# ScalarE takes part of two norms and of the picks; weight split and attention slots move

### Which function is being tuned?

```python
xn = layernorm(x)
s = attn0(xn)     # 16 heads, top-8 of the scores, heads mixed before and after
g = silu(ffn0(xn))  # gate, top 2 of 8 experts: silu((xn W1+b1)*(xn W3+b3)) W2+b2, then Wf
x = x + s * g
xn = layernorm(x)
# attn1: one head; channels attend to channels
h = layernorm(xn) * norm_w + norm_b
q, k, v = split(h @ qkv_w.T + qkv_b)
w = softmax(einsum('ncq,nck->nqk', q, k * scale), axis=2)
s = einsum('nqk,nck->ncq', w, v).reshape(B, L, D) @ proj_w.T + proj_b + xn
g = silu(ffn1(xn))  # router, top 2 of 8 experts of fixed capacity: relu(buf W1+b1) W2+b2
x = x + s * g
```

### Which lines change?

- The norm of x for rows 4 to 7 goes from VectorE to ScalarE (scale and bias of an activation), in ScalarE's queue ahead of the copies of turned rows 0 to 3.
- W1 and W3 are loaded whole, after the folds, into space that x takes afterwards. ScalarE takes the high parts behind its other setup copies, VectorE the low ones in place of GpSimd. The load of x waits for them.
- ScalarE norms the second attention's input and scales the first pick of each token, both of which VectorE did.
- Three slots instead of four stand in a unit of the second half, and picks and gates sit at other slots.

```diff
@@ SyncE
-            for e in range(2):
-                for i, w in enumerate((W1, W3)):
-                    sp.dma_start(raw13[:, e, i * HID0:(i + 1) * HID0], w[e]).then_inc(raw_in[e], 16)
...
-            for e in range(2, E0):
-                sp.wait_ge(w13_split, e - 1)
-                for i, w in enumerate((W1, W3)):
-                    sp.dma_start(raw13[:, e % 2, i * HID0:(i + 1) * HID0], w[e]).then_inc(raw_in[e % 2], 16)
             sp.wait_ge(chunk_read.sem, chunk_read.at(0, 8 * HC))
             sp.wait_ge(su_pe, R_COPIED)
+            for i, w in enumerate((W1, W3)):
+                sp.dma_start(raw13[:, :, i * HID0:(i + 1) * HID0], w.rearrange("e c h -> c e h")).then_inc(raw_in, 16)
...
+            sp.wait_ge(w13_split, E0)
             sp.dma_start(x1_all.rearrange("p b (t c) -> p (b t) c", c=C), x.rearrange("b (t p) c -> p (b t) c", p=P)
                          ).then_inc(x1_in, 16)
@@ GpSimd
-            for e in range(E0):
-                pool.wait_ge(w13_high, e + 1)
-                pool.tensor_tensor(w13_hl[:, e, 1, :], raw13[:, e % 2, :], w13_hl[:, e, 0, :], ALU.subtract
-                                   ).then_inc(w13_split, 1)
@@ ScalarE
+            def normal0(r):
+                act.wait_ge(nbias0_ready, 1)
+                for t in range(r * NT, (r + 1) * NT):
+                    xb = xn_all[:, r, (t % NT) * C:(t % NT + 1) * C]
+                    ins = act.activation(xb, xb, ACT.Identity, bias=nbias0[:, t - BLOCKS // 2:t - BLOCKS // 2 + 1],
+                                         scale=rstd[:, t:t + 1])
+                ins.then_inc(xn0b_ready, 1)
             for r in range(B):
+                if r < B // 2:
+                    normal0(r + B // 2)
                 act.wait_ge(xn0T_ps, r + 1)
...
-                for e in range((0, 3)[i], (3, E0)[i]):
-                    high13(e)
...
+            act.wait_ge(raw_in, 32)
+            for e in range(E0):
+                act.activation(w13_hl[:, e, 0, :], raw13[:, e, :], ACT.Copy).then_inc(w13_high, 1)
...
+                if i % 8 == 5 and i // 8 + 1 < B:
+                    hnorm(i // 8 + 1)
                 if i in TAKE_Z:
+                    half_z(TAKE_Z[i])
                     tanh_z(TAKE_Z[i])
+            def hnorm(r):
+                if r >= 2:
+                    act.wait_ge(hT_ps.sem, r - 1)
+                for t in range(NT):
+                    ins = act.activation(hn[r % 2][:, t, :], xn_all[:, r, t * C:(t + 1) * C], ACT.Identity,
+                                         bias=nbias1[:, r, t:t + 1], scale=rstd1[:, r, t:t + 1])
+                ins.then_inc(hn_ready.sem, 1)
+            def half_z(r):
+                act.wait_ge(taken[r % 3].sem, 16 * PICKS * (r // 3 + 1))
+                if r >= 2:
+                    act.wait_ge(out_ready.sem, r - 1)
+                for t in range(NT):
+                    ins = act.activation(z[r % 2][:, t * C:(t + 1) * C], y_pick[r % 3][:, 0, t, :], ACT.Copy,
+                                         scale=p_pick[:, r, t:t + 1])
+                ins.then_inc(z_half.sem, 1)
@@ VectorE
-            for t in range(BLOCKS):
+            for t in range(BLOCKS // 2):
...
             scale_chunks(4, wo_sb, post_col)
+            for e in range(E0):
+                dve.wait_ge(w13_high, e + 1)
+                dve.tensor_tensor(w13_hl[:, e, 1, :], raw13[:, e, :], w13_hl[:, e, 0, :], ALU.subtract).then_inc(w13_split, 1)
...
             def biased(r):
+                dve.wait_ge(hn_ready.sem, r + 1)
...
-                for t in range(NT):
-                    dve.tensor_scalar(z[r % 2][:, t * C:(t + 1) * C], got[:, 0, t, :], p_pick[:, r, t:t + 1], None, ALU.mult)
-                dve.drain()
+                dve.wait_ge(z_half.sem, r + 1)
@@ the slots, on every engine that has them
-        TAKE_Z = {16: 0, 24: 1, 32: 2, 36: 3, 44: 4, 52: 5, 60: 6, SLOTS_C: 7}
-        GATES = {18: 0, 26: 1, 34: 2, 38: 3, 46: 4, 54: 5, 62: 6, SLOTS_C + 1: 7}
+        TAKE_Z = {6: 0, 10: 1, 15: 2, 23: 3, 37: 4, 47: 5, 55: 6, SLOTS_C: 7}
+        GATES = {14: 0, 22: 1, 30: 2, 38: 3, 46: 4, 54: 5, 62: 6, SLOTS_C + 1: 7}
...
-                slot = 4 * (n - E1)
+                slot = 3 * (n - E1)
...
-            for i in range(4 * E1, SLOTS_C):
+            for i in range(3 * E1, SLOTS_C):
```

More of the change, by code:

```diff
@@ L235, in build @@
         y0_sb = [wv_flat[:, i * T:(i + 1) * T] for i in range(2)]
-        raw13 = attn[:, 0:2 * T].rearrange("p (i n) -> p i n", i=2)
+        raw13 = arena[:, 0:4096].rearrange("p (e n) -> p e n", e=E0)
+        nbias0 = sb("nbias0", [P, BLOCKS // 2])
         xn0T = [xnT[:, :], facc[:, :, :].rearrange("p t c -> p (t c)")]
@@ L252, in build @@
         cw = sb("cw", [P, 2, C])
+        nbias1 = sb("nbias1", [P, B, NT])
         cwT = sb("cwT", [P, 2, C])
@@ L283, in build @@
         x_in = [sem(f"x_in{i}") for i in range(2)]
-        raw_in = [sem(f"raw_in{i}") for i in range(2)]
+        raw_in = sem("raw_in")
+        nbias0_ready = sem("nbias0_ready")
+        xn0b_ready = sem("xn0b_ready")
         biases_in = sem("biases_in")
@@ L398, in build @@
         hn_ready = sig0("hn_ready")
+        nbias1_ready = sem("nbias1_ready")
+        z_half = sig0("z_half")
         hT_ps = sig0("hT_ps")
@@ L913, in _ @@
                 act.activation(xn0T[r % 2], (tr, sa)[r % 2][:, :], ACT.Copy).then_inc(xn0T_ready, 1)
-            def high13(e):
-                act.wait_ge(raw_in[e % 2], 32 * (e // 2 + 1))
-                act.activation(w13_hl[:, e, 0, :], raw13[:, e % 2, :], ACT.Copy).then_inc(w13_high, 1)
             for i in range(2):
@@ L1137, in _ @@
                     evacuate_c(slot + 2)
-                    evacuate_c(slot + 3)
                 if n == 1:
@@ L1142, in _ @@
                     act.activation(xn_all[:, B - 1, :], flat(xn1), ACT.Copy).then_inc(xn1_kept.sem, 16)
-            for i in range(4 * E1, SLOTS_C):
+                if n == E1 - 1:
+                    act.wait_ge(nbias1_ready, 1)
+                    act.wait_ge(xn1_kept.sem, xn1_kept.at(B, 0))
+                    hnorm(0)
+            for i in range(3 * E1, SLOTS_C):
                 evacuate_c(i)
+            half_z(B - 1)
             tanh_z(B - 1)
@@ L1164, in _ @@
                 dve.tensor_scalar(veps[:, half], mv[:, half, 1], EPS, None, ALU.add).then_inc(var0_ready, 1)
-            for t in range(BLOCKS):
-                if t % 16 == 0:
-                    dve.wait_ge(rstd0_ready, t // 16 + 1)
+            for t in range(BLOCKS // 2):
+                if t == 0:
+                    dve.wait_ge(rstd0_ready, 1)
+                if t == 2 * NT:
+                    dve.wait_ge(rstd0_ready, 2)
+                    dve.scalar_tensor_tensor(out=nbias0[:, :], in0=mv[:, BLOCKS // 2:BLOCKS, 0], scalar=-1.0,
+                                             in1=rstd[:, BLOCKS // 2:BLOCKS], op0=ALU.mult, op1=ALU.mult
+                                             ).then_inc(nbias0_ready, 1)
                 xb = xn_all[:, t // NT, (t % NT) * C:(t % NT + 1) * C]
@@ L1507, in y_of @@
                                   c2_b[:, n % E1, :].unsqueeze(1).to_broadcast([P, 3, C]), ALU.add).then_inc(y_ready.sem, 1)
[L1509 to L1512, removed]
-                for t in range(NT):
-                    ins = dve.tensor_scalar(hn[r % 2][:, t, :], xn_all[:, r, t * C:(t + 1) * C], mv1[:, r, t, 0:1],
-                                            rstd1[:, r, t:t + 1], ALU.subtract, ALU.mult)
-                ins.then_inc(hn_ready.sem, 1)
             def biased(r):
+                dve.wait_ge(hn_ready.sem, r + 1)
                 x = xn_all[:, r, :].rearrange("p (t c) -> p t c", t=NT)
@@ L1569, in evacuate_c @@
                     dve.tensor_tensor(xn_all[:, r, :], c_bank(i), xn_all[:, r, :], ALU.add).then_inc(s1_ready.sem, 1)
-                if i % 8 == 5 and i // 8 + 1 < B:
-                    hnorm(i // 8 + 1)
                 if name == "v":
@@ L1613, in _ @@
                     y_of(n - 1)
-                if n >= E1:
-                    evacuate_c(slot + 3)
                 if n == E1 - 1:
-                    dve.wait_ge(xn1_kept.sem, xn1_kept.at(B, 0))
-                    hnorm(0)
+                    dve.wait_ge(rstd1_ready.sem, rstd1_ready.at(B, 0))
+                    dve.scalar_tensor_tensor(out=nbias1[:, :, :], in0=mv1[:, :, :, 0], scalar=-1.0, in1=rstd1[:, :, :],
+                                             op0=ALU.mult, op1=ALU.mult).then_inc(nbias1_ready, 1)
             y_of(UNITS_E - 1)
-            for i in range(4 * E1, SLOTS_C):
+            for i in range(3 * E1, SLOTS_C):
                 evacuate_c(i)
@@ L1648, in _ @@
                 if r < B:
-                    pe.wait_ge(xn0_ready, r + 1)
+                    pe.wait_ge(*((xn0_ready, r + 1) if r < B // 2 else (xn0b_ready, r + 1 - B // 2)))
                     if r >= 2:
@@ L2047, in _ @@
                     down(n - 1, 2)
-                if n >= E1:
-                    c_slot(slot + 3)
                 if n == 1:
```

### What does the profiler show before the change?

How to read it: one execution, slowest core, us unless ns; L and a number is a source line. 1 busy time by engine, 2 the same in 40 slices (tenths; PEclk the granted TensorE clock), 3 DMA queues, 4 the chain that set the end, 5 groups by cost and what they waited for, 6 DMA issues and landing times.

```text
span 1625.5 us, 32996 instructions
## 1 busy us (share of the span) xinstructions
PE 1404.4 (86%) x10065; PEld 1210.1 (74%) x10065; DVE 1123.1 (69%) x3665; ACT 775.2 (48%) x1609; POOL 907.5 (56%) x1778
## 2 busy tenths in 40 slices
PE   4197599699999999999999999999999999895825
PEld 4144477589889888888988988888888888774723
DVE  5672366467878878878878887887886877543635
ACT  1100244346656666656665665665665665321211
POOL 3487377646545655565574574565556677243260
PEclk9998699889999999999999999999999999997967
DMA  7413222230000000000000000000000000121220
GB/s 240 147 39 121 77 74 80 85 99 10 3 16 10 8 13 14 8 16 13 10 16 11 10 11 9 18 6 15 14 8 10 20 10 10 33 70 44 64 56 20
DMA packets 67197, 62.53 MB, mean 38 GB/s; under 512 B 10841, under 2 KB 53956, under 8 KB 67027
## 3 DMA queue, kind: packets, MB, share of 16 engines
q1 hardware_dynamic: 58834, 45.22, 9.2%
q0 software_dynamic: 8192, 15.23, 3.3%
HBM read 32.88 MB, written 25.17 MB: 36 GB/s over the span
## 4 chain that ended last, share of the span: by engine, by line
PE 61%; DVE 13%; issue 7%; POOL 6%; another core or an unknown queue 5%; ACT 3%; DMA 2%; POOLq 1%; DVEq 1%; SPq 1%; ACTq 0%
PE sa L1806 14%; PE sc L1784 11%; PE mb L1813 10%; PE tr L1795 7%; PE sc L1636 4%; DVE kept L1353 3%; DVE top L1343 2%; PE sc L1734 2%; PE mb L1974 2%; POOL attn L810 2%; PE sc L1786 2%; PE tr L1642 1%; PE sa L1847 1%; PE sc L1962 1%
## 5 line engine op out<-in xcount | busy, mean ns | idle before, releaser
L810 POOL TENSOR_SCALAR attn<-kept,rden 128x128 f32<-128x128 f32 (+3 forms) x512 | 288.0, 563 | 404.7 <-DVE rden L1357 309.0
L1806 PE MATMUL sa<-wv,attnT 128*128 128x128 f32 x2560 | 382.2, 280 | 11.1 <-ACT wv L979 10.2
L1343 DVE MAX8 top<-sc 128x8 f32<-128x144 f32 (+3 forms) x512 | 263.2, 514 | 175.2 <-PE sc L1786 172.9
L1784 PE MATMUL sc<-k_hl,x_hl 128*128 128x272 f32 (+3 forms) x1920 | 366.4, 310 | 1.5 <-issue 1.5
L1806 PEld LDWEIGHTS sa<-wv,attnT 128*128 128x128 f32 x2560 | 326.7, 192 | 39.5 <-ACT wv L979 39.0
L1003 ACT ACTIVATE attnT<-tr 128x128 f32<-128x128 f32 (+3 forms) x512 | 224.1, 438 | 268.5 <-PE tr L1795 257.1
L997 ACT ACTIVATE ex<-sc,nmax 128x144 f32<-128x144 f32 (+3 forms) x512 | 277.1, 541 | 88.7 <-DVE nmax L1345 80.7
L1784 PEld LDWEIGHTS sc<-k_hl,x_hl 128*128 128x128 f32 x1920 | 283.1, 191 | 14.1 <-issue 2.2
L1353 DVE SCALAR_TENSOR_TENSOR kept<-sc,top,ex 128x144 f32<-128x144 f32 (+3 forms) x512 | 289.5, 565 | 1.9 <-issue 1.1
L1795 PE MATMUL tr<-ident,attn 128*128 128x128 f32 x1280 | 228.9, 277 | 26.6 <-POOL attn L810 24.0
L1795 PEld LDWEIGHTS tr<-ident,attn 128*128 128x128 f32 x1280 | 139.5, 142 | 35.3 <-POOL attn L810 31.9
(11 more groups left out here) (315 smaller groups left out, 1986.6 us busy)
## 6 DMA issues: line engine op xcount, KB each, us to landing
x_slots<-sg SPq DMA_DIRECT2D x1, 4608.0 KB, 18.2
y_pick<-x_slots SPq DMA_DIRECT2D x18, 256.0 KB, 3.1
y_slots<-wv SPq DMA_DIRECT2D x18, 256.0 KB, 2.4
x_slots<-sg SPq DMA_DIRECT2D x1, 2560.0 KB, 24.0
attn<-L_ffn_W SPq DMA_DIRECT2D x16, 128.0 KB, 3.8
fb<-L_ffn_b SPq DMA_DIRECT2D x2, 1024.0 KB
xn_xn<-arena SPq DMA_DIRECT2D x8, 256.0 KB, 2.3
fb<-L_ffn_W SPq DMA_DIRECT2D x8, 256.0 KB, 5.7
```

The costliest lines, as they stand in the source:

```text
L810: pool.tensor_scalar(dst, src[:, NM:NM + P * (t + 1)], rden[:, t:t + 1], 1.0, ALU.mult, ALU.mult).then_inc(attn_ready.sem, 1)
L1343: dve.max(top8[:, t, :], src).then_inc(top_done.sem, 1)
L1784: pe.matmul(dst[:, lo:hi], x_hl[:, a, t * P:(t + 1) * P], k_hl[:, m, k, lo:hi], start=(i == 0), stop=(i == 2 and hi < w), skip_group_check ...
L1806: ins = pe.matmul(sa[:, t * C:(t + 1) * C], src[:, j * P:(j + 1) * P], wv[:, j, k, :], start=False, stop=False, skip_group_check=True)
```

### How long did it take before?

| | |
|---|---|
| median of three executions | 1627.53 us |
| the profiled execution | 1627.25 us, span 1625.5 us |
| busy, PE / DVE / POOL / ACT | 86% / 69% / 56% / 48% |
| chain that ended last | PE 61%, DVE 13%, issue 7%, POOL 6%, another core or an unknown queue 5% |
| DMA traffic in the first fortieth of the span | 240 GB/s |
| setup, second expert half with the tail | 0 to 180 us, 1437 to 1625.5 us |

### What was expected?

The prediction took the chain to order the work in the setup up to the first expert group and in the second attention behind the second expert half. It summed 1627 + 10 (setup) - 2 (second half) = 1635 us, range 1612 to 1649.

### Faster or slower?

New time over old: 1.0142, so slower.

The changed kernel takes 1652.03 us, median of ten executions, against 1626.74 us for the kernel before beside it: 1.0142 of its time, 95% interval 1.0115 to 1.017, so 25 us by the medians. One of its ten executions took 2076.90 us at a granted TensorE clock of 0.646, where the other nine have 0.940 to 0.946; the ratio leaves it out. The forecast was 1635 in a range of 1612 to 1649.

What follows compares the result with a forecast made beforehand.

Steps and rivals of the forecast that it cites:

- The weights' leaving brings routing and scatter 7 us forward.: Setup, front: with the weight copies gone, VectorE's 7.85 us wait for ScalarE's exponential falls away; routing and scatter 7 us earlier.
- The load of x holds back the first group's rows, so TensorE starts 10 us later, near 191.: Setup, back: x's 2 MB load, 9 us, goes ahead of the first group's rows on one queue; TensorE starts 10 us later.
- The units gain 7 to 8 us, as each loses a slot of about 1 us and the picks cost nothing net.: Second expert half: each unit loses one slot of about 1 us of TensorE work; units gain some 7 to 8 us.
- Eight more slots lengthen the tail by 14 us, VectorE's lighter load gives 8 back: net 6.: Tail: eight slots move in, +14 us; norms and half the picks leave VectorE, some 8 us over five rows; loses 6.
- The range's top, 1649 us,: Whole kernel: slow end of the forecast range, 1612 to 1649 us around 1635; slower by over 0.5% had chance 0.45.

### Why was the prediction wrong?

**The main cause of the slowdown** is where the second attention's slots and picks now stand in the second expert half. With only these moved in the kernel before, it took 1649.49 us against 1627.65, 1.0124; with only these put back in the changed kernel, 1622.02, 0.9965. The changed kernel is 1.0142. The number of slots and the places of the picks moved together in both runs. Of the loss behind unit 7, the largest single piece that a run of its own shows is row 3's eight gathers: they follow the first 24 with no more than the usual 0.30 us between two gathers, and the compute engines stand until a long burst is over. Holding just these eight back shortened the stretch of the units from 100.0 to 88.5 us and the time from 1652.03 to 1644.46 us.

The prediction's steps, one by one:

- *The weights' leaving brings routing and scatter 7 us forward.* Right in kind, too small: the first scatter moved from 77.29 to 66.84 us, 10.45. VectorE's wait for the exponential fell from 7.85 to 0.38 us. Not two but six of VectorE's operations sped up, by 4.9 us together and not 2; one comparison fell from 2.13 to 1.23. Before, GpSimd was splitting weights beside each of the six.
- *The load of x holds back the first group's rows, so TensorE starts 10 us later, near 191.* The mechanism was right, the size was not: the rows waited 10.3 us (173.68 to 183.99), but everything ahead came earlier than reckoned, and the turn slipped from 180.24 to 183.99, +3.75. ScalarE's last copy ended 11.5 us earlier and not 7, as did GpSimd's last scatter (159.64 us against 170.78, 11.1). With x behind the first two group loads the turn came at 173.41, so the order of the loads cost more than the setup lost as a whole. That fits the Trainium skill, DMA: Bandwidth & Descriptors, section "Queues, rings and completion order": on each DMA engine the descriptors of a ring are consumed in ring order. The trace agrees: with the order swapped the turn moved by 10.6 us, some 1.5 of which came from work ahead that ended earlier in that execution.
- *The units gain 7 to 8 us, as each loses a slot of about 1 us and the picks cost nothing net.* This is the step that failed. From unit 7's output to unit 15's it took 100.0 us instead of 85.2. The prediction had named both the early pick and row 3's gathers at once, and priced neither. The wait of 7.9 us at the first pick showed no cost of its own: with the picks of rows 0 to 3 moved later the units took 88.7 us, with the eight gathers alone held back 88.5. The gathers were the price of the standstill. The saved slots were worth under a microsecond in the four units after the standstill (35.6 us, 36.4 before), and the last two units lost 4.7 us: in the trace a pick stands ahead of their output and TensorE runs at a mean granted clock of 0.89, a mix of its two levels 1.2 and 2.4 GHz, where it had 1.00. Ahead of the matmuls at that clock TensorE had stood 2.99 us for VectorE's output. That last part is read from the trace and was not tried.
- *Eight more slots lengthen the tail by 14 us, VectorE's lighter load gives 8 back: net 6.* The net came near by luck (6.4 us longer, from 83.7 to 90.1, and 1.3 less behind the last row), for neither term held as it stood. With slots and picks moved while VectorE kept its work, the tail grew by 7.1 us (83.7 to 90.8); with ScalarE's share in place the same move cost 14.9 (75.2 to 90.1). And ScalarE's share shortened the tail by 8.5 us with four slots and old places, but by 0.7 with the new ones (90.8 to 90.1). What the eight slots cost by themselves stays open, as the picks moved with them. At the new places a pick of 1.27 us on ScalarE and 1.14 on VectorE stands between the exponential and the sum of the softmax. Rows 5 and 6 took 15.17 and 14.25 us; with their picks moved to the stage of the second half of q and k they took 10.54 and 11.54, though the time of that kernel, 1653.51 us, does not show it beyond its interval. The work taken off VectorE was read too small, as 1.02 and 0.6 us per row; its timeline before has 1.10 for the norm and 0.86 for the pick.
- *The range's top, 1649 us,* fell short because no term stood for a longer standstill; its 19.41 us entered the sum as if they happened anyway. It ends only behind the burst's last gather: VectorE stood 19.43 us with 24 gathers and 27.91 with 32.

### What carries over to other kernels?

A consumer placed earlier frees its buffer earlier, and what then starts is part of the price: here it let eight gathers join a burst behind whose end the compute engines had to wait. Work taken off an engine is worth what its new place leaves of it: the same share of ScalarE was worth 8.5 us at one set of slots and 0.7 at another, where ScalarE's pick stood on each row's chain. A load that waits for a buffer belongs behind the loads that the next stage waits for, if they share a queue.

### What did the runs show of the hardware that was not expected?

During a run of 24 or 32 gathers issued by GpSimd with pauses of 0.30 us, VectorE went on for 14 to 17 us and then stood until 4 to 6 us behind the end of the last gather, with ScalarE and TensorE all but idle too. The last gather starts at 1480.8 and VectorE is back at 1485.9 before, 1493.8 and 1500.2 after, 1486.5 and 1491.8 with row 3's eight gathers held back. Through a burst of eight gathers at 1501 us, before, TensorE worked on, VectorE stood at most 3.46 us and ScalarE 5.68. The setup shows the like: while GpSimd scatters rows with 64 such DMAs, TensorE's matmuls after come singly, 0.7 to 2.8 us apart, from 146.8 us on. They come in a row again from 165.1 us, 4.5 us behind the end of the last scatter.

```profile
159.64 0.96 POOL L680 DMA_INDIRECT x_slots<-arena,take  x1 [0.30 <-issue]
160.16 0.37 PE L1728 MATMUL sa<-hh 128*128 128x128 f32 x1 [2.43 <-issue]
162.27 0.37 PE L1728 MATMUL sa<-hh 128*128 128x128 f32 x1 [1.74 <-issue]
```

The releaser is not in the profile. A want of instructions would fit that TensorE's rare matmuls in the long standstill come singly too, some 2 us apart (at 1475.6, 1477.7 and 1479.8 after), but it is not shown.

The Trainium skill, Runtime: NRT & Kernel Launch, section "Instruction fetch mechanics", says that each engine's sequencer fetches its code over a DMA queue of its own while it runs, and that the cost is mostly hidden. The trace has such queues (84 and 85 packets after). The DMA table, taken in short windows, shows when: in the long standstill after, they carry a packet at 1472 us and the next only at 1503.8, when VectorE has been back for 3.6 us; before, at 1463.9 and 1488.9, with VectorE back at 1485.9. So no packet of code is seen to end the standstill, and its cause stays open.
